# Latent weight fold with both heads of a pair stacked in 128 rows

## What was changed

W_qr's heads now lie on top of each other in 128 rows, and W_kr's heads in two diagonal blocks with zeros between them, so one matmul of 128 rows and 128 columns gives both heads' first products. The remainder of the first product (64 channels) is copied by ScalarE into two diagonal blocks whose other halves GpSimd sets to zero, so that one matmul of 128 columns adds it for both heads. The copy of that remainder becomes two copies, of 64 x 64 each, and its buffer has two slots. Within a call the products come as: 64-column weights first, then 128-column weights; the third products of pair i-2 now come ahead of the second products of pair i-1. The zeros are set once, at the start of the last round. The loaded array grows from 192 KB to 224 KB a pair.

```diff
-LOW = 2 * (CQ + L + KW)
+LOW = CQ + 2 * L + KW
...
-    def first_products(self, pe, i, bank):
-        pe.wait_ge(self.s_w[i % self.SLOTS], i // self.SLOTS * 32 + 32)
-        for h in range(2):
-            wqr, wkr = self.low_part(0, CQ, i, h), self.low_part(CQ, L, i, h)
-            nc.tensor.matmul(m.bank[:, bank, L * h:L * h + L], wqr[:, 0:P], wkr, start=True, stop=True)
-            nc.tensor.matmul(m.bank[self.rows(i), bank, 2 * L + L * h:3 * L + L * h], wqr[:, P:CQ], wkr,
-                             start=True, stop=True)
-        for h in range(2):
-            wkv, wo = self.tall_part(KW + D, L, i, h), self.tall_part(KW + D + L, D, i, h)
-            last = nc.tensor.matmul(m.bank[L * h:L * h + L, bank, 4 * L:4 * L + D], wkv, wo, start=True, stop=True)
-        last.then_inc(self.s_a, 1)
-
-    def second_products(self, pe, i, bank):
...
+    def zeros(self, pool):
+        for h in range(2):
+            if h:
+                pool.wait_ge(self.s_zero, h)
+            self.nc.gpsimd.memset(self.f1B[L * h:L * h + L, :, 1 - h, :], 0.0).then_inc(self.s_zero, 1)
+        pool.wait_ge(self.s_zero, 2)
+
+    def products(self, pe, i, bank_a, bank_b):
+        second, third = i - 1, i - 2
+        if i < PAIRS:
+            a = bank_a()
+            pe.wait_ge(self.s_w[i % self.SLOTS], i // self.SLOTS * 32 + 32)
+            wqr, wkr = self.low_part(0, CQ, i), self.low_part(CQ, 2 * L, i)
             for h in range(2):
+                nc.tensor.matmul(m.bank[L * h:L * h + L, a, 2 * L + L * h:3 * L + L * h], wqr[:, P:CQ], wkr[:, L * h:L * h + L],
+                                 start=True, stop=True)
+            for h in range(2):
+                wkv, wo = self.tall_part(KW + D, L, i, h), self.tall_part(KW + D + L, D, i, h)
+                nc.tensor.matmul(m.bank[L * h:L * h + L, a, 4 * L:4 * L + D], wkv, wo, start=True, stop=True)
+            nc.tensor.matmul(m.bank[:, a, 0:2 * L], wqr[:, 0:P], wkr, start=True, stop=True).then_inc(self.s_a, 1)
+        if i:
+            b = bank_b()
+            if third >= 0:
+                pe.wait_ge(self.read_b, third + 1)
+                for k in range(KD):
+                    for h in range(2):
+                        at = 2 * L + 2 * L * k + L * h
+                        last = nc.tensor.matmul(m.bank[:, b, at:at + L], self.tall_part(KW, D, third, h)[:, P * k:P * k + P],
+                                                self.f2[third % 2][:, h, :], start=True, stop=True)
+            if second < PAIRS:
+                pe.wait_ge(self.read_a, second + 1)
+                pe.wait_ge(self.s_zero, 2)
+                nc.tensor.matmul(m.bank[:, b, 0:2 * L], self.low_part(CQ + 2 * L, KW, second),
+                                 self.f1B[:, second % 2].rearrange("p h n -> p (h n)"), start=True, stop=False)
                 for h in range(2):
...
+                    last = nc.tensor.matmul(m.bank[:, b, L * h:L * h + L], self.tall_part(0, KW, second, h),
+                                            self.f1A[:, second % 2, h, :], start=False, stop=(h == 1))
+            last.then_inc(self.s_b, 1)
...
-        nc.scalar.activation(self.f1B[self.rows(i)],
-                             bank[self.rows(i), n, 2 * L:4 * L].rearrange("p (h n) -> p h n", h=2), ACT.Copy)
+        for h in range(2):
+            rows = slice(L * h, L * h + L)
+            nc.scalar.activation(self.f1B[rows, i % 2, h, :], bank[rows, n, 2 * L + L * h:3 * L + L * h], ACT.Copy)
```

More of the change, by code:

```diff
@@ L811, in folded @@
                     e = ROUNDS - 1
[L812 to L815, removed]
+                    fold.products(pe, i, lambda: take(FOLD_A[i], e, e), lambda: take(FOLD_B[i], e, e))
                 def rest(e, s):
@@ L1168, in front @@
                 def front(e, s):
+                    if last_round(e):
+                        pool.wait_ge(vj.sem, vj.after(e, LAST_CONV))
+                        pool.wait_ge(qj.sem, qj.after(e, ("sr",)))
+                        pool.wait_ge(ph.sem, ph.after(e, ("ec", 3)))
+                        fold.zeros(pool)
                     pool.wait_ge(pm.sem, pm.after(e - 1, ("xt", 1, GR - 1)))
@@ L1394, in __init__, with low_part @@
         self.wouts = pool.part("wz").rearrange("p (i n) -> p i n", i=PAIRS)
[L1395 to L1402, removed]
+        parts = [pool.part("w"), pool.part("raw")]
+        self.tall = [parts[n // 2][:, n % 2 * TALL:n % 2 * TALL + TALL] for n in range(self.SLOTS)]
+        self.low = [parts[n // 2][:, 2 * TALL + n % 2 * LOW:2 * TALL + n % 2 * LOW + LOW] for n in range(self.SLOTS)]
+        at = 2 * (TALL + LOW)
+        self.f1A = parts[0][:, at:at + 4 * L].rearrange("p (b h n) -> p b h n", b=2, h=2)
+        self.f1B = parts[1][:, at:at + 4 * L].rearrange("p (b h n) -> p b h n", b=2, h=2)
+        self.f2 = [p[:, at + 4 * L:at + 6 * L].rearrange("p (h n) -> p h n", h=2) for p in parts]
+        self.s_a, self.s_b, self.read_a, self.read_b, self.s_zero = (
+            m.sem(f"fold_{n}") for n in ("a", "b", "read_a", "read_b", "zero"))
         self.s_w = [m.sem(f"fold_w{n}") for n in range(self.SLOTS)]
[L1405 to L1410, removed]
+    def low_part(self, at, width, i):
+        return self.low[i % self.SLOTS][:, at:at + width]
     def tall_part(self, at, width, i, h):
@@ L1416, in load @@
         n = i % self.SLOTS
-        eng.dma_start(self.low[n][self.rows(i)], self.d["mla_low"][i]).then_inc(self.s_w[n], 16)
+        eng.dma_start(self.low[n], self.d["mla_low"][i]).then_inc(self.s_w[n], 16)
         eng.dma_start(self.tall[n], self.d["mla_tall"][i]).then_inc(self.s_w[n], 16)
-    def first_products(self, pe, i, bank):
-        nc, m = self.nc, self.m
-        pe.wait_ge(self.s_w[i % self.SLOTS], i // self.SLOTS * 32 + 32)
-        for h in range(2):
-            wqr, wkr = self.low_part(0, CQ, i, h), self.low_part(CQ, L, i, h)
-            nc.tensor.matmul(m.bank[:, bank, L * h:L * h + L], wqr[:, 0:P], wkr, start=True, stop=True)
-            nc.tensor.matmul(m.bank[self.rows(i), bank, 2 * L + L * h:3 * L + L * h], wqr[:, P:CQ], wkr,
-                             start=True, stop=True)
-        for h in range(2):
-            wkv, wo = self.tall_part(KW + D, L, i, h), self.tall_part(KW + D + L, D, i, h)
-            last = nc.tensor.matmul(m.bank[L * h:L * h + L, bank, 4 * L:4 * L + D], wkv, wo, start=True, stop=True)
-        last.then_inc(self.s_a, 1)
@@ L1470, in copy_second @@
         if i - 1 < PAIRS:
-            last = t.tensor_copy(self.f2[:, (i - 1) % 2], bank[:, n, 0:2 * L].rearrange("p (h n) -> p h n", h=2))
+            last = t.tensor_copy(self.f2[(i - 1) % 2], bank[:, n, 0:2 * L].rearrange("p (h n) -> p h n", h=2))
         if i >= 2:
@@ L2464 @@
     wcq = inputs["L0_xattn_w_kc_q"].transpose(0, 2, 1)
-    arrays["mla_low"] = np.concatenate([pairs(inputs["L0_xattn_W_qr"].transpose(0, 2, 1)),
-                                        pairs(inputs["L0_xattn_W_kr"].transpose(0, 2, 1)), pairs(wcq[:, P:])], -1)
+    apart = np.zeros((PAIRS, 2, L, 2, L), np.float32)
+    for h in range(2):
+        apart[:, h, :, h] = inputs["L0_xattn_W_kr"].transpose(0, 2, 1)[h::2]
+    arrays["mla_low"] = np.concatenate([inputs["L0_xattn_W_qr"].transpose(0, 2, 1).reshape(PAIRS, P, CQ),
+                                        apart.reshape(PAIRS, P, 2 * L), wcq[:, P:].reshape(PAIRS, P, KW)], -1)
     arrays["mla_tall"] = np.concatenate([pairs(wcq[:, :P]), pairs(inputs["L0_xattn_Wq"].reshape(HEADS, P, D)),
```

## What the kernel has to compute

```python
# 16 heads, K=128, D_CQ=192, R=64
q_hk = (hidden_q @ Wq.T).reshape(b, s, H, K)
q_big = jnp.einsum('bshk,hkq->bshq', q_hk, w_kc_q)
q_r = jnp.einsum('bshq,hqr->bhsr', q_big, W_qr)
k_r = jnp.einsum('bld,hdr->bhlr', kv_rope, W_kr)
scores = jnp.einsum('bhsr,bhlr->bhsl', q_r, k_r)
...
ctx_lat = jnp.einsum('bhsd,hkd->bshk', ctx_c, w_kc_kv)
out = ctx_lat.reshape(b, s, H * K) @ Wo.T
```

## The kernel as it stood

| | before |
|---|---|
| median of 3 runs | 779.39 us |
| the profiled execution's own time | 785.03 us |
| its span, core 7 (slowest; all cores 766.7 to 783.1) | 783.1 us |
| TensorE busy | 695.2 us (89%) |
| VectorE busy | 437.1 us (56%) |
| ScalarE busy | 323.5 us (41%) |
| GpSimd busy | 176.6 us (23%) |
| mean granted TensorE clock of the cores | 0.928 (core 7) to 0.951 (core 2) |

### Its profile

One profiled execution on the slowest core, in us unless ns is written; L12 is line 12 of the kernel. 1 busy time (PEld: TensorE's weight loads), 2 busy tenths in 40 slices (PEclk: granted clock), 3 DMA queues, 4 the chain that ended last, 5 costly groups with the idle time before them and its releaser, 6 DMA issues. The chain is left out here.

```text
span 783.1 us, 16579 instructions; the slowest of 8 cores (766.7 to 783.1 us)
## 1 busy us (share of the span) xinstructions
PE 695.2 (89%) x6888; PEld 535.1 (68%) x6888; DVE 437.1 (56%) x889; ACT 323.5 (41%) x733; POOL 176.6 (23%) x163
## 2 busy tenths in 40 slices
PE   4978899888988898999987789999999998878998
PEld 3757787678777786788976445555556885645765
DVE  1896787688878698333542466666663224342111
ACT  3924643356315541222221466666663212452221
POOL 1040028000830056000150123333332000331211
PEclk9979999999999999665798899999999999889999
DMA  7430200202030304022004800000000592000700
GB/s 207 125 99 3 97 15 8 104 3 110 1 110 4 97 1 148 15 87 92 1 1 153 317 1 1 1 1 2 1 1 1 164 385 121 1 1 11 291 1 7
DMA packets 12617, 54.58 MB, mean 70 GB/s; under 512 B 2496, under 2 KB 6208, under 8 KB 8320
## 3 DMA queue, kind: packets, MB, share of 16 engines
q1 hardware_dynamic: 12112, 53.19, 19.9%
q10 hardware_dynamic: 432, 0.34, 0.2%
HBM read 53.35 MB, written 0.13 MB: 68 GB/s over the span
## 5 line engine op out<-in xcount | busy, mean ns | idle before, releaser
L1724 POOL TENSOR_SCALAR room<-room 128x1601 f32<-128x1601 f32 x32 | 51.3, 1602 | 127.4 <-DVE room L1713 127.4
L1178 POOL TENSOR_TENSOR dn_R<-dn_vp,dn_ks 128x512 f32<-128x512 f32 x8 | 10.0, 1269 | 253.6 <-DVE dn_ks L1336 253.6
L765 PE MATMUL bank<-xnT,pool 128*128 128x256 f32 x256 | 65.0, 410 | 1.8 <-DVE dn_AT L1253 1.8
L1692 DVE TENSOR_REDUCE room<-bank 128x1 f32<-128x800 f32 x64 | 60.6, 987 | 10.5 <-PE bank L1551 10.2
L1551 PE MATMUL bank<-room 64*128 64x400 f32 (+1 forms) x256 | 56.9, 551 | 3.9 <-ACT room L1645 2.8
L765 PEld LDWEIGHTS bank<-xnT,pool 128*128 128x128 f32 x256 | 50.8, 204 | 11.3 <-issue 3.1
L1645 ACT ACTIVATE room<-bank,room 128x800 f32<-128x800 f32 x32 | 29.8, 933 | 55.2 <-DVE room L1695 55.2
L1020 ACT ACTIVATE pool<-bank 128x512 f32<-128x512 f32 x32 | 18.6, 593 | 80.4 <-PE bank L765 62.8
L1566 PE MATMUL bank<-ident,room 128*128 128x128 f32 x384 | 48.7, 277 | 0.4 <-DVE pool L1703 0.4
L1579 PE MATMUL bank<-pool,room 128*64 128x256 f32 (+1 forms) x364 | 45.5, 386 | 2.4 <-ACT room L1660 2.4
L1566 PEld LDWEIGHTS bank<-ident,room 128*128 128x128 f32 x384 | 45.8, 148 | 0.7 <-DVE pool L1703 0.6
(11 more groups left out here) (304 smaller groups left out, 1470.7 us busy)
## 6 DMA issues: line engine op xcount, KB each, us to landing
pool<-in_m_w SPq DMA_DIRECT2D x12, 1152.0 KB, 8.9
pool<-in_dn_w SPq DMA_DIRECT2D x3, 2048.0 KB, 8.9
pool<-in_mla_tall SPq DMA_DIRECT2D x8, 704.0 KB, 5.1
room<-in_m_w SPq DMA_DIRECT2D x4, 1152.0 KB, 29.6
pool<-in_dn_wz SPq DMA_DIRECT2D x4, 1024.0 KB, 8.5
dn_wo<-in_dn_wo SPq DMA_DIRECT2D x4, 1024.0 KB, 5.5
pool<-in_dn_w SPq DMA_DIRECT2D x2, 1024.0 KB, 12.5
room<-in_mla_turned SPq DMA_DIRECT2D x1, 1602.0 KB, 8.8
```

The source lines that it names most:

```text
L765: last = nc.tensor.matmul(m.bank[:, bank, SEQ * a:SEQ * a + SEQ], w[:, k, 2 * hf + a, HW * ch:HW * ch + HW], m.xnT[:, k, :], start=(k == 0 ...
L1692: nc.vector.tensor_reduce(nh[:, u % 2, half:half + 1], m.bank[:, 2 * half:2 * half + 2, 0:width], mybir.AxisListType.XY, ALU.max, negate=T ...
L1724: nc.gpsimd.tensor_scalar(prob[:, u % 2, :], prob[:, u % 2, :], rec[:, u % 2:u % 2 + 1], 1.0, ALU.mult, ALU.mult).then_inc(s_pn, 1)
```

## On the chip

Run time went down by 2.5%.

The kernel takes 761.45 us (median of 4 runs, 760.38 to 762.73) against 779.37 us before (4 runs, 779.2 to 780.48): a ratio of 0.9751, 95% interval 0.9705 to 0.9796. That is 17.9 us less, where 773 us (762 to 781) had been forecast. Some executions of the experiments further down were disturbed on one die, so their times and ratios are those of the undisturbed executions alone.

The account below looks back on a forecast made before the run. The prediction took TensorE to bound the fold's stretch; about 5 us saved over eight pairs, perhaps a microsecond from the order, and nothing counted for the clock gave 773 us, with a range of 762 to 781 us.

Parts of the forecast that it names:

- The direction and the place: Kernel faster by over 0.2%, chance 0.72; what TensorE no longer does in the fold leaves the path in full.
- about 0.6 us a pair, or 5 us over eight: Fold: eight 64-column records a pair, about 1.5 us, become four of 128 columns, 0.8 to 0.95 us.
- a microsecond: Fold: what the better order of products by shape may add to the saving.
- its own row: Profile row behind the fold estimate: a 128-column record costs 0.12 us at full clock, 3.7 us over 32.
- the uncertain part: TensorE's granted clock: fold stretches at 0.84 or 0.50, the solver's at 0.50, TensorE busy throughout.
- up to another 10 us: Fold and solver: possible extra gain if denser products hold TensorE's clock up.
- The way to the other side: A shorter fold never reaches full clock, loses over 1 us a level, ends about 782 us; slower: chance 0.17.

## Looking back

### Why the prediction was wrong

The direction and the place held. TensorE sets the time of the last round, and nearly all that it saves there leaves the kernel: the stretch from the fold's first product to its last went from 88.9 to 65.8 us (mean of the cores), and what follows it takes 374.5 to 379.5 us in both kernels. TensorE's idle time in the stretch rose from 3.0 to 7.5 us; about half of the rise is waits for VectorE, whose work thus did not fit under TensorE's as fully as forecast, and half is the stalls told of at the end. GpSimd's zeros and ScalarE's added copy, forecast to cost nothing, appear in none of TensorE's waits.

**The main cause** of the 17.9 us is that within the fold TensorE no longer changes its tile shape (the rows and columns of its array that a product uses) from one product to the next. A call, the group of weight products between two levels of the solver, had nine such changes and has one. In the traces the gain has two parts of about equal size: time saved at equal clock, which the experiments put down mostly to the shapes, and a higher clock, of which they explain a part.

First, at equal clock: a call fell from 4.30 to 2.63 us, 1.67 us, or 13.4 us for eight pairs. Two kernels in between divide it. In the first, the order is new and the products with W_qr's last 64 columns run over 128 rows, but each of the two wide products is still two of 64 columns over 64 rows: a call takes 3.77 us. The 0.53 us saved so far lie almost all in the products of W_qr and W_kr, which used to alternate between tiles of 64 and of 128 columns. In the second, the same four products run over 128 rows, in the same order: 3.08 us. So ending the alternation of rows alone makes 0.69 us, though it doubles the arithmetic of these products. Joining the four into two makes the last 0.45 us. The old products merely grouped by shape saved 0.62 us a call, counted up to the solver's second group of products, and brought the kernel to 0.978 of its time before, some 17 us less, counting the clock. In the timeline two records cost 0.36 us when 64 and 128 rows alternate, and 0.26 us in a row of one shape. The Trainium skill says it on its page "TensorEngine Tiling (Array Packing)", section Key Properties: changing the tiling mode drains TensorE. By that rule alternating shapes must cost more than equal ones, and the trace agrees, by these 0.36 and 0.26 us.

Second, the mean granted clock in the fold's stretch rose from 0.72 to 0.93, between the levels of 1.2 and 2.4 GHz. The new kernel with its third products computed three times has a call of 4.42 us at full clock, no shorter than the old one, and still runs this stretch at 0.96 in 77.4 us instead of 88.9. These 11.5 us come with the clock, without any shorter call. Taking the added products out again gives the other 11.6 us, to 65.8. Together these are 23.1 us, of single traced executions; the timed runs keep 17.9 of them, and how the two parts share in those is not measured.

**The step that failed** is the size of the saving in the fold: "about 0.6 us a pair, or 5 us over eight", and "a microsecond" for the better order. It measured 1.67 us a pair at full clock, 13.4 us. The eight records over 64 rows were priced rightly, at about 1.5 us a pair (1.46 at full clock). The four of 128 columns that replace them were put at 0.8 to 0.95 us and took 0.61, so this exchange saved 0.85 us a pair. Their estimate was too high by its own row: 0.12 us at full clock is 0.14 us at a clock of 0.84, not 0.20. The larger miss is in the records that the change keeps. They were left at their old price but for that one microsecond in all, and in the new order, among neighbours of their own shape, they became 0.82 us a pair cheaper, 6.6 us. The trace before showed this price: in one stretch of full clock two records cost 0.26 us in a row of one shape and 0.36 us when the rows alternate.

**The clock** was named as the uncertain part with "up to another 10 us", and put at nothing in the sum. In the traces it gave 11.5 us. No row stood behind the 10 us, so that they came near is luck. The way to the other side, that a shorter fold would never reach the full clock, did not come about: the cores had a mean of 0.88 to 0.97 there. With 13.4 us in place of 6 the sum would have stood at 766 us, inside the range of 762 to 781 us; it takes the clock as well to reach the 761.45 us measured.

**What stays open** is what in the old sequence lowered the clock. Kind matters: the same products, grouped, had 0.90 in place of 0.72, and 64 rows in place of 128 in four products of a call lowered it from 0.95 to 0.87, by one traced execution each. But the old sequence with three of four third products left out, a call of 3.64 us with its changes of shape kept, also rose, to 0.81. Neither the mixing nor the length explains the clock alone, and before the change core 2 held the full clock over three levels of the old sequence.

### What to carry to other kernels

Where small products of different shapes stand between each other, first group them by the shape of their tiles, and pad with zeros to equal rows where that is cheap: doubling the arithmetic was faster than changing the shape (a call of 3.08 against 3.77 us). Price a product from a run of equal ones and from an alternating run at the same granted clock; the difference is the cost of the change. And when TensorE is busy all the time at half its clock, count what a sequence with fewer changes of shape may give back as a term of its own, not as a tail.

### What was not expected of the hardware

Two products with weights of 64 columns that write different halves of the output partitions cost little: in the kernel after, their four records (L1434) take 0.17 us (325.90 to 326.07), while the four over 64 x 64 that all write the same half took 0.32 us in the old products grouped by shape. The two also differ in rows, so which of the two makes it is not shown.

The faster sequence also met stalls that the kernel before hardly has. Kernel after, core 2, timeline of TensorE:

```profile
343.91 1.17 PE L857 MATMUL bank<-dn_Ec 64*64 64x64 f32 x54 [0.37 <-DVE dn_Ec L1311]
347.09 0.39 PE L857 MATMUL bank<-dn_Ec 64*64 64x64 f32 x10 [2.02 <-issue]
```

In the middle of the solver's products TensorE stands still for 2.02 us, and the trace shows nothing that it waits for; core 6 has 2.84 us at the same record, core 3 only 0.85. Over the last round such stalls add up to 1.9 to 3.8 us on every core after the change, and before it to 0.9 us on core 0, 0.3 us on core 6 and none on the others. Most stand at the same two places of the program: ahead of the last record of L857 in one level, and ahead of its last ten in a later one. Behind the four longest (1.47 us on cores 1 and 7, 2.02 and 2.84 us) the clock fell to 0.50 for several microseconds; behind the others it did not. About when the two longest begin, a 16 KB packet of the DMA queue for instructions starts (at 344.9 us on core 2, at 337.5 on core 6), but what TensorE waits for was not tested.
